# GNN stack, first transformer convolution: the subtraction of edge-count rows moves from VectorE to GpSimd

## The chip, the cores and the metric

The kernel runs on one core of one Trainium2 chip. The metric is the device time of one execution in microseconds, taken as the median of several runs. Engines are named as in the profile: PE is TensorE, DVE is VectorE, ACT is ScalarE, POOL is GpSimd and SP is SyncE, which here only issues DMA.

## The reference, cut to what matters

Four graph layers run one after the other on 3125 nodes with 64 features and 100,000 edges. The part that the change touches is the first of four transformer convolutions of the second layer:

```python
logits = jnp.sum(q[dst] * k[src], axis=-1) / jnp.sqrt(jnp.asarray(d, h.dtype))
m = jax.ops.segment_max(logits, dst, num_segments=n)
e = jnp.exp(logits - m[dst])
s = jax.ops.segment_sum(e, dst, num_segments=n)
a = e / s[dst]
agg = jax.ops.segment_sum(a[:, None] * v[src], dst, num_segments=n)
return agg + h @ Ws + bs
```

Edges between the same two nodes have the same logit, so the kernel works with a dense matrix instead: for every target node and every source node it needs the logarithm of the number of edges between them, adds it to the score `q . k`, and takes a softmax over all 3125 sources.

## The kernel before

**The count matrix.** An earlier phase has written running counts to DRAM (`prefix`): one row of 3200 floats for each small group of edges. The counts of one target node are the difference of two such rows, the one up to its last edge (`upto`) and the one ahead of its first (`before`). The first convolution (`l == 0`, tiles named `c_...`) makes the logarithms out of them and stores them to DRAM (`logs`); the three later convolutions load them from there.

**Chunks and loops.** The target nodes are handled in 25 chunks of 128 (one node per partition). The first convolution has no hardware loop: `loop` writes `body(c, c)` out 25 times, and each engine has its own program of those bodies. The engines work ahead of each other by fixed distances. In body c:

- PE transposes the exponentials of chunk c in seven groups (`turn`), multiplies them with `v` (`apply`) and computes the scores of chunk c+2 (`look`).
- ACT copies groups 0, 2, 4 and 6 of the transposed chunk out of PSUM (`scalar_even`), takes the logarithm of the counts of chunk c+3 (`scalar_logs`, two halves of 1536 and 1589 columns, ahead of group 2's copy) and the exponentials of chunk c+1.
- DVE copies groups 1, 3 and 5 (`vector_odd`), adds scores and logarithms and takes the maximum for chunk c+2 (`vector_peak`, four pieces, then `vector_neg`), repairs the logarithm of zero for chunk c+3 (`vector_logs`, two halves), and at its end subtracts the two gathered rows of chunk c+4 (`vector_counts`).
- POOL issues the two gathers of each chunk (`pool_counts`): the row `upto` lands in `logs[k]`, one of three buffers, and the row `before` in one of two.
- SP stores the finished logarithms of each chunk to DRAM (`load`).

**What orders them.** The first gather of chunk c waits until all four maxima of chunk c-3 are taken (`peaked`) and its store has landed (`stored`), since both use the same buffer. The second gather waits until the subtraction of chunk c-2 is done (`counted`). ACT's logarithm waits for `counted`, and DVE's repair for `logged`. Every engine runs its program strictly in order.

Of the kernel before, what the change touches and what calls it, by code (L numbers as in the profile page):

```python
# [24 lines left out]
N = 3125  # L25
F = 64
M = 32
NC = -(-N // P)
# [838 lines left out]
HALVES = [(0, 3 * SW), (3 * SW, N)]  # L867
# [4 lines left out]
class Softmax:  # L872
# [80 lines left out]
    def pool_counts(self, pool, upto, before):  # L953

        def gather(c):
            k = c % self.buffers
            if c >= self.buffers:
                pool.wait_ge(self.peaked, (c - self.buffers + 1) * NS)
                pool.wait_ge(self.stored[k], 16 * (c // self.buffers))
            pool.indirect_dma_start(self.logs[k][:, :], None, self.prefix_d,  # L960
                                    bass.IndirectOffsetOnAxis(upto[:, c:c + 1].bitcast(U32), 0)).then_inc(self.upto_in[k], 16)
            if c >= 2:
                pool.wait_ge(self.counted, c - 1)
            pool.indirect_dma_start(self.before[c % 2][:, :], None, self.prefix_d,
                                    bass.IndirectOffsetOnAxis(before[:, c:c + 1].bitcast(U32), 0)).then_inc(self.before_in[c % 2], 16)

        for c in range(NC):
            gather(c)

    def vector_counts(self, dve, c):  # L970
        dve.wait_ge(self.upto_in[c % self.buffers], 16 * (c // self.buffers + 1))
        dve.wait_ge(self.before_in[c % 2], 16 * (c // 2 + 1))
        logs = self.logs[c % self.buffers]
        dve.tensor_tensor(logs[:, 0:N], logs[:, 0:N], self.before[c % 2][:, 0:N], ALU.subtract).then_inc(self.counted, 1)

    def scalar_logs(self, act, c):
        act.wait_ge(self.counted, c + 1)
        for lo, hi in HALVES:
            part = self.logs[c % self.buffers][:, lo:hi]
            act.activation(part, part, ACT.Ln, bias=self.tiny[:, 0:1], scale=float(np.e)).then_inc(self.logged, 1)  # L980

# [122 lines left out]
def conv_phase(nc, io, dram, keep, l):  # L1104

    with phase(nc, f"c{l}") as ph:
# [6 lines left out]
        sm = Softmax(nc, ph, dram, l, ring=3, buffers=3, unroll=3, ahead=2, counts=(l == 0))  # L1113
# [16 lines left out]
        h = keep["x"] if l == 0 else keep["h"]  # L1130

        @block.sync
        def _(sp):
            sp.wait_ge(blank, 1)
            for to, pair in ((wq, "qq"), (wk, "kk"), (wvs, "vs")):
                for lo, of in zip((0, F), pair):
                    sp.dma_start(to[0:F, lo:lo + F], W[of]).then_inc(loaded, 16)
                    sp.dma_start(to[F:AUG, lo:lo + F], row(B[of])).then_inc(loaded, 16)
            sp.dma_start(gain[:, :], row(g_d).to_broadcast([P, F])).then_inc(loaded, 16)
            sp.dma_start(offset[:, :], row(b_d).to_broadcast([P, F])).then_inc(loaded, 16)  # L1140
            sm.load(sp)
# [81 lines left out]
        @block.vector  # L1223
        def _(dve):
            for t in (wq, wk, wvs):
                ins = dve.memset(t[F:P, :], 0.0)
            ins.then_inc(blank, 1)
            dve.memset(hT[F:P, :], 1.0)
            if l == 0:
                dve.memset(sm.tiny[:, :], 1e-18)  # L1230
            sm.vector_fold(dve, keep["ident"])
            dve.wait_ge(turned, 1)
            dve.tensor_copy(hT[0:F, :], flat[0:F, 0:NP]).then_inc(copied, 1)
            dve.wait_ge(mm, 3)
            vs = flat[:, 0:NC * P].rearrange("p (c f) -> p c f", f=P)
            dve.tensor_copy(v[:, :, :], vs[:, :, 0:F]).then_inc(sm.ready, 1)
            dve.tensor_copy(res[:, :, :], vs[:, :, F:P]).then_inc(copied, 1)
            sm.vector_counters(dve)
            if l == 0:
                for c in range(3):  # L1240
                    sm.vector_counts(dve, c)
                for c in range(2):
                    for hf in range(2):
                        sm.vector_logs(dve, c, hf)

            def of_pair(b, lo, m):
                return flat[:, 2 * SW * (b % 2):2 * SW * (b % 2) + m]

            for c in range(2):
                for b in range(NS):  # L1250
                    sm.vector_peak(dve, c, c, b, of_pair, scored)
                sm.vector_neg(dve, c, c)
            if l == 0:
                sm.vector_counts(dve, 3)
                for hf in range(2):
                    sm.vector_logs(dve, 2, hf)

            def body(c, i):

                def peak(b):  # L1260
                    if sm.has(c + 2):
                        sm.vector_peak(dve, c + 2, i + 2, b, of_pair, scored)

                def logs(hf):
                    if l == 0 and sm.has(c + 3):
                        sm.vector_logs(dve, c + 3, hf)

                sm.vector_odd(dve, c, 1)
                peak(0)
                sm.vector_odd(dve, c, 3)  # L1270
                peak(1)
                logs(0)
                sm.vector_odd(dve, c, 5)
                peak(2)
                peak(3)
                if sm.has(c + 2):
                    sm.vector_neg(dve, c + 2, i + 2)
                logs(1)
                sm.vector_out(dve, c, i)
                if l == 0 and sm.has(c + 4):  # L1280
                    sm.vector_counts(dve, c + 4)

            sm.loop(dve, body)
            s = Steps(dve, dv)
            sm.vector_mean(dve, s, agg)
            dve.wait_ge(dv, s.n)
            s.do(dve.tensor_tensor(res[:, :, :], res[:, :, :], agg, ALU.add))
            if l:
                s.do(dve.tensor_tensor(res[:, :, :], res[:, :, :], h[:, :, :], ALU.add))
            norm_vector(dve, s, w, 1, res[:, :, :], agg)  # L1290
            dve.wait_ge(dv, s.n)

            def per_feature(vec):
                return vec[:, :].rearrange("p (o f) -> p o f", o=1).to_broadcast([P, NC, F])

            dve.wait_ge(loaded, 16 * 14)
            s.do(dve.tensor_tensor(agg, agg, per_feature(gain), ALU.mult))
            s.do(dve.tensor_tensor(agg, agg, per_feature(offset), ALU.add))
            s.do(dve.tensor_scalar(keep["h"][:, :, :], agg, 0.0, None, ALU.max))
            if l == 3:  # L1300

                s.do(dve.tensor_tensor(res[:, :, :], keep["x"][:, :, :], keep["h"][:, :, :], ALU.add))
                norm_vector(dve, s, w, 2, res[:, :, :], keep["x"][:, :, :])
# [875 lines left out]
```

## Time and profile before

| | |
|---|---|
| median of 3 runs | 4413.01 us (4412.38 to 4413.6) |
| the profiled execution: time | 4417.68 us |
| the profiled execution: span | 4415.9 us |
| DVE busy over the span | 2988.6 us (68%) |
| PE busy over the span | 2842.1 us (64%) |
| POOL busy over the span | 1820.7 us (41%) |
| mean granted TensorE clock | 0.806 |

The profile's page gives busy times over the whole program, which has eleven phases with barriers between them. The first convolution takes up only the stretch from 1384 to 1866 us, so what the change is worth is to be read from the timeline there. Times in the rows are us from the start of the span. The time lies 1.8 us above the span and 4.7 us above the median of the runs.

### The profile page before, as it was taken

What the parts mean: (1) busy time and instruction counts of PE and PEld (TensorE: products, weight loads), DVE (VectorE), ACT (ScalarE), POOL (GpSimd) and SP (SyncE); (2) the same over time, 40 slices, a digit from 0 to 9 for tenths busy, and PEclk for the clock granted to TensorE, in tenths of its full rate; (3) what the DMA queues carried; (4) which work ended last, traced back from release to release, by engine and by line L of the source; (5) the groups of instructions that cost most, each with busy time, mean ns of one, the idle gap of its engine ahead of it and who ended that gap; (6) DMA issues with size and microseconds to landing.
All of it is one profiled execution on the core that took longest, in us unless ns stands there. A gap on an engine that the chain in (4) does not pass through costs nothing. (4 is left out here: it accounts for less than half of the span.)

```text
span 4415.9 us, 59376 instructions
## 1 busy us (share of the span) xinstructions
PE 2842.1 (64%) x19382; PEld 2072.4 (47%) x19382; DVE 2988.6 (68%) x4550; ACT 1238.1 (28%) x1942; POOL 1820.7 (41%) x1799
## 2 busy tenths in 40 slices
PE   1055555555525577689789789634766767774497
PEld 1033333333313344456556556423656656663365
DVE  9477777777532788746646556627778778784796
ACT  0011111111111577445345345300111111111284
POOL 4577777777740122000000000047777777771000
PEclk9977777777756798899899899855877877877698
DMA  5066666666621688344144134124566556561252
GB/s 186 22 152 169 165 169 176 172 172 166 152 47 76 251 325 316 146 158 159 51 155 159 68 140 160 42 51 90 106 118 119 108 115 123 108 123 36 84 201 88
DMA packets 736961, 598.41 MB, mean 136 GB/s; under 512 B 485479, under 2 KB 675748, under 8 KB 713324
## 3 DMA queue, kind: packets, MB, share of 16 engines
q1 hardware_dynamic: 462650, 389.91, 31.2%
q0 software_dynamic: 62880, 140.49, 11.4%
q10 hardware_dynamic: 211282, 66.03, 6.2%
q8 instruction: 92, 1.51, 0.1%
q14 instruction: 57, 0.47, 0.0%
HBM read 395.62 MB, written 200.61 MB: 135 GB/s over the span
## 5 line engine op out<-in xcount | busy, mean ns | idle before, releaser
L498 POOL DMA_INDIRECT ms_got_s<-table_src,ms_st_src x782 | 798.1, 1021 | 246.3 <-issue 235.8
L1588 POOL DMA_INDIRECT sh_got_s<-sheaf_src,sh_st_src x782 | 772.5, 988 | 243.3 <-issue 237.7
L1067 DVE CUSTOM_DVE_ANT_0 c_xs<-c_pa,c_logs 128x1024 f32<-128x1024 f32 (+1 forms) x400 | 379.2, 968 | 196.3 <-PE c_pa L1178 116.6
L126 POOL DMA_INDIRECT spread<-dst_tab,first_idx x25 | 24.3, 970 | 1131.6 <-DVEq L100 1124.3
L1011 PE MATMUL c_pa<-c_esT,c_v 128*64 128x128 f32 (+1 forms) x5000 | 400.9, 287 | 85.9 <-DVE c_esT L1081 59.4
L1770 PE MATMUL sh_pin<-ident,sh_term 128*128 128x128 f32 x3200 | 416.5, 298 | 24.9 <-DVEq L1686 24.9
L1770 PEld LDWEIGHTS sh_pin<-ident,sh_term 128*128 128x128 f32 x3200 | 414.1, 215 | 26.4 <-DVEq L1686 26.4
L1011 PEld LDWEIGHTS c_pa<-c_esT,c_v 128*64 128x64 f32 (+1 forms) x5000 | 278.7, 139 | 224.5 <-issue 119.8
L1178 PE MATMUL c_pa<-c_kT,c_q_st 64*128 64x512 f32 (+1 forms) x800 | 344.4, 552 | 43.1 <-DVE c_peaks L1067 27.6
L993 PE MATMUL c_pa<-ident,c_xs 128*128 128x128 f32 x2500 | 370.7, 287 | 0.0
L1037 ACT ACTIVATE c_xs<-c_xs,c_neg 128x1536 f32<-128x1536 f32 x200 | 317.7, 1589 | 57.9 <-DVE c_neg L1076 57.7
L628 PE MATMUL ms_pc<-ms_hot_l,ms_hot_x 128*125 128x256 bf16 (+1 forms) x1408 | 204.2, 305 | 198.6 <-DVE ms_hot_l L532 198.3
L1181 PE MATMUL c_pa<-c_kT,c_q_st 64*128 64x512 f32 x600 | 327.1, 655 | 0.0
L628 PEld LDWEIGHTS ms_pc<-ms_hot_l,ms_hot_x 128*125 128x125 bf16 x1408 | 168.3, 176 | 326.1 <-issue 326.0
L549 DVE TENSOR_TENSOR ms_sums<-ms_pc,ms_sums 125x256 f32<-125x256 f32 x704 | 297.6, 423 | 27.7 <-DVE ms_run_max L573 9.6
L993 PEld LDWEIGHTS c_pa<-ident,c_xs 128*128 128x128 f32 x2500 | 276.6, 143 | 71.3 <-issue 71.1
L1031 ACT ACTIVATE c_esT<-c_pa 128x512 f32<-128x512 f32 (+1 forms) x400 | 203.9, 513 | 374.2 <-PE c_pa L993 373.5
L1081 DVE COPY c_esT<-c_pa 128x512 f32<-128x512 f32 x300 | 206.7, 689 | 135.8 <-PE c_pa L993 135.4
L1786 PE MATMUL sh_pout<-ident,sh_run 128*128 128x128 f32 x400 | 86.9, 357 | 235.0 <-ACT sh_out_t L1849 235.0
L1681 DVE TENSOR_TENSOR sh_term<-sh_got_s,sh_pin 128x2048 f32<-128x2048 f32 x104 | 230.9, 2281 | 0.9
L1178 PEld LDWEIGHTS c_pa<-c_kT,c_q_st 64*128 64x128 f32 x800 | 139.5, 195 | 185.2 <-issue 135.1
L1701 DVE TENSOR_TENSOR_SCAN sh_run<-sh_cont,sh_run,sh_pin 128x512 f32<-128x512 f32 x100 | 128.0, 1280 | 107.7 <-PE sh_pin L1770 104.0
(365 smaller groups left out, 5016.4 us busy)
## 6 DMA issues: line engine op xcount, KB each, us to landing
c_logs<-logs SPq DMA_DIRECT2D x75, 1562.5 KB, 6.5
prefix<-ms_sums SPq DMA_DIRECT2D x44, 1792.0 KB
logs<-c_logs SPq DMA_DIRECT2D x25, 1562.5 KB, 7.9
at_logs<-logs SPq DMA_DIRECT2D x25, 1562.5 KB
runs<-ms_out_t ACTq DMA_DIRECT2D x200, 128.0 KB
sh_cont<-cont SPq DMA_DIRECT2D x100, 256.0 KB
sums<-sh_out_t ACTq DMA_DIRECT2D x100, 256.0 KB
ms_seq<-in_dst_seq SPq DMA_DIRECT2D x200, 64.1 KB
```

Source lines behind the costliest of these rows:

```text
L498: pool.indirect_dma_start(got_s[u][:, i, q, :], None, dram["table_src"], bass.IndirectOffsetOnAxis(st_src[u][:, i, q:q + 1].bitcast(U32), ...
L549: dve.tensor_tensor(sums[u][:, at:at + 2, :], pc[j % 4][0:ND5 * HI, 2 * g:2 * g + 2, :], base.to_broadcast([ND5 * HI, 2, LOW]), ALU.add).t ...
L628: ins = pe.matmul(pc[j % 4][0:ND5 * HI, i:end, :], hot_x[k % 2][:, 4 * h + i, 0:ND5 * HI], hot_l[k % 2][:, 4 * h + i, :].rearrange("p (o n ...
L993: ins = pe.transpose(self.pa[0:m, 4 + g % 3, P * j:P * j + P], self.xs[i % self.ring][:, P * k:P * k + m], ident)
L1011: ins = pe.matmul(self.pa[lo:lo + F, 7, 0:P], self.v[0:m, k, :], self.esT[0:m, k, :], start=(k < 2), stop=(k >= NC - 2), tile_position=(0, ...
L1037: act.activation(part, part, ACT.Exp, bias=self.neg[i % self.unroll][:, 0:1], accum_out=self.parts[:, ds(c * 2 + h, 1)]).then_inc(self.exp ...
L1067: dve.tensor_tensor_reduce(xs[:, lo:lo + m], scores(b, lo, m), logs[:, lo:lo + m], 1.0, -3e38, ALU.add, ALU.max, self.peaks[:, b:b + 1]).t ...
L1178: ins = pe.matmul(pa[:, 2 * (b % 2), 0:min(m, SW)], q[0:F, :], kT[0:F, lo:lo + min(m, SW)], start=True, stop=True, tile_position=(0, 0))
L1181: ins = pe.matmul(pa[:, 2 * (b % 2) + 1, 0:m - SW], q[F:P, :], kT[F:P, lo + SW:lo + m], start=True, stop=True, tile_position=(F, 0))
L1588: pool.indirect_dma_start(got_s[r][:, 4 * i + k, :], None, dram["sheaf_src"], bass.IndirectOffsetOnAxis(st_src[u][:, i, k:k + 1].bitcast(U ...
L1681: s.mark(dve.tensor_tensor(terms[k][:, :, :].rearrange("p t (a h) -> p t a h", a=4), got_s[r][:, :, 2 * H16 + H16 * b:2 * H16 + H16 * (b + ...
L1770: ins = pe.matmul(pin[j % 2][:, P * (i % 4):P * (i % 4) + P], term[:, 4 * i + 2 * k:4 * i + 2 * k + 2, :].rearrange("p t f -> p (t f)"), k ...
```

## The change

The subtraction of chunk c leaves DVE's program and goes into POOL's, in the two halves that ACT uses; `counted` now counts halves, and ACT's logarithm waits for its own half alone. POOL's program becomes: gathers of chunk 0, then for each c the gathers of chunk c+1, and behind them the subtraction of chunk c. Buffers, shapes, DMAs and everything on PE and SP stay as they are.

```diff
             if c >= 2:
-                pool.wait_ge(self.counted, c - 1)
+                pool.wait_ge(self.counted, 2 * c - 2)
             pool.indirect_dma_start(self.before[c % 2][:, :], None, self.prefix_d,
                                     bass.IndirectOffsetOnAxis(before[:, c:c + 1].bitcast(U32), 0)).then_inc(self.before_in[c % 2], 16)
 
+        def subtract(c):
+            pool.wait_ge(self.upto_in[c % self.buffers], 16 * (c // self.buffers + 1))
+            pool.wait_ge(self.before_in[c % 2], 16 * (c // 2 + 1))
+            for lo, hi in HALVES:
+                logs = self.logs[c % self.buffers][:, lo:hi]
+                pool.tensor_tensor(logs, logs, self.before[c % 2][:, lo:hi], ALU.subtract).then_inc(self.counted, 1)
+
+        gather(0)
         for c in range(NC):
-            gather(c)
-
-    def vector_counts(self, dve, c):
-        dve.wait_ge(self.upto_in[c % self.buffers], 16 * (c // self.buffers + 1))
-        dve.wait_ge(self.before_in[c % 2], 16 * (c // 2 + 1))
-        logs = self.logs[c % self.buffers]
-        dve.tensor_tensor(logs[:, 0:N], logs[:, 0:N], self.before[c % 2][:, 0:N], ALU.subtract).then_inc(self.counted, 1)
+            if c + 1 < NC:
+                gather(c + 1)
+            subtract(c)
 
     def scalar_logs(self, act, c):
-        act.wait_ge(self.counted, c + 1)
-        for lo, hi in HALVES:
+        for h, (lo, hi) in enumerate(HALVES):
+            act.wait_ge(self.counted, c * 2 + h + 1)
             part = self.logs[c % self.buffers][:, lo:hi]
             act.activation(part, part, ACT.Ln, bias=self.tiny[:, 0:1], scale=float(np.e)).then_inc(self.logged, 1)
```

DVE's calls of `vector_counts` go: three ahead of chunk 0's maxima, one for chunk 3 ahead of the loop, and the one at the end of each body.

What that does to POOL's program, from where it enters the first convolution, before (`c_logs` is the buffer that takes the row `upto`, `c_before` the other; each pair of rows is one chunk's two gathers):

```order
L1143 UNCONDITIONAL_BRANCH
L960 DMA c_logs<-prefix,upto 128x3200
L964 DMA c_before<-prefix,upto_before 128x3200
L960 DMA c_logs<-prefix,upto 128x3200
L964 DMA c_before<-prefix,upto_before 128x3200
L960 DMA c_logs<-prefix,upto 128x3200
L964 DMA c_before<-prefix,upto_before 128x3200
```

And after, at the same place:

```order
L1147 UNCONDITIONAL_BRANCH
L960 DMA c_logs<-prefix,upto 128x3200
L964 DMA c_before<-prefix,upto_before 128x3200
L960 DMA c_logs<-prefix,upto 128x3200
L964 DMA c_before<-prefix,upto_before 128x3200
L972 TENSOR_TENSOR c_logs<-c_logs,c_before 128x1536
L972 TENSOR_TENSOR c_logs<-c_logs,c_before 128x1589
L960 DMA c_logs<-prefix,upto 128x3200
L964 DMA c_before<-prefix,upto_before 128x3200
L972 TENSOR_TENSOR c_logs<-c_logs,c_before 128x1536
L972 TENSOR_TENSOR c_logs<-c_logs,c_before 128x1589
```

The two halves of a subtraction now stand behind the gathers of the next chunk, and this goes on to chunk 24, whose subtraction has no gather ahead of it.

DVE's program before, at the seam between two bodies of the loop (L1067 is a piece of the maximum, L986 the second half of the repair, L1085 the copy of the sums, L1081 the copy of group 1 of the next body):

```order
L1067 ISA c_xs,c_peaks<-c_pa,c_logs 128x53
L1067 ISA c_peaks 128x1
L1073 TENSOR_REDUCE c_neg<-c_peaks 128x1
L1076 TENSOR_SCALAR c_neg<-c_neg 128x1
L986 SCALAR_TENSOR_TENSOR c_logs<-c_logs 128x1589
L1085 COPY c_sums<-c_pa 128x128
L974 TENSOR_TENSOR c_logs<-c_logs,c_before 128x3125
L1081 COPY c_esT<-c_pa 128x512
```

The same seam after (the line numbers of DVE's functions are four higher):

```order
L1071 ISA c_xs,c_peaks<-c_pa,c_logs 128x53
L1071 ISA c_peaks 128x1
L1077 TENSOR_REDUCE c_neg<-c_peaks 128x1
L1080 TENSOR_SCALAR c_neg<-c_neg 128x1
L990 SCALAR_TENSOR_TENSOR c_logs<-c_logs 128x1589
L1089 COPY c_sums<-c_pa 128x128
L1085 COPY c_esT<-c_pa 128x512
```

The 3125-column subtraction between the copy of the sums and the next body's first copy is gone from DVE; nothing else on it moves.

## Rows read from the trace of the kernel before

**Rows 1.** Busy us (x instructions) of PE, PEld, DVE, ACT, POOL; granted clock; DMA share; GB/s.

```profile
1465.00:1818.00 353.00, 263.77 (x1992) 169.90 (x1994) 294.80 (x397) 243.66 (x292) 70.36 (x44) 0.88 0.81 312
```

**Rows 2.** Waits, stretch 1442 to 1820: total us, times, longest.

```profile
ACT c_logs L980 <- DVE c_logs L974: 94.2, 25, 12.6
```

**Rows 3.** Timeline of one body: start, duration, engine, line, operation, [idle before].

```profile
1634.92 0.15 DVE L1076 TENSOR_SCALAR c_neg<-c_neg 128x1 f32<-128x1 f32 x1
1634.97 0.94 POOL L960 DMA_INDIRECT c_logs<-prefix,upto  x1 [9.94 <-DVE c_peaks L1067]
1634.99 1.82 DVE L986 SCALAR_TENSOR_TENSOR c_logs<-c_logs 128x1589 f32<-128x1589 f32 x1
...
1636.21 1.41 POOL L964 DMA_INDIRECT c_before<-prefix,upto_before  x1 [0.30 <-issue]
...
1636.94 3.40 DVE L974 TENSOR_TENSOR c_logs<-c_logs,c_before 128x3125 f32<-128x3125 f32 x1
...
1640.37 3.09 ACT L980 ACTIVATE c_logs<-c_logs,c_tiny 128x1536 f32<-128x1536 f32 x2 [3.14 <-DVE c_logs L974]
...
1643.36 0.57 ACT L1031 ACTIVATE c_esT<-c_pa 128x512 f32<-128x512 f32 x1
...
1643.99 0.66 PE L1011 MATMUL c_pa<-c_esT,c_v 128*64 128x128 f32 x8 [1.32 <-ACT c_esT L1031]
...
1648.88 0.15 DVE L1076 TENSOR_SCALAR c_neg<-c_neg 128x1 f32<-128x1 f32 x1
```

**Rows 4.** Timeline of the body ahead of that one.

```profile
1618.40 0.15 DVE L1076 TENSOR_SCALAR c_neg<-c_neg 128x1 f32<-128x1 f32 x1
...
1624.25 3.09 ACT L980 ACTIVATE c_logs<-c_logs,c_tiny 128x1536 f32<-128x1536 f32 x2 [3.10 <-DVE c_logs L974]
...
1627.88 1.12 PE L1011 MATMUL c_pa<-c_esT,c_v 128*64 128x128 f32 x8 [0.81 <-ACT c_esT L1031]
```

**Rows 5.** Timeline, DVE: first and last of the 22 L1076 of bodies 0 to 21.

```profile
1499.47 0.15 DVE L1076 TENSOR_SCALAR c_neg<-c_neg 128x1 f32<-128x1 f32 x1
...
1816.20 0.15 DVE L1076 TENSOR_SCALAR c_neg<-c_neg 128x1 f32<-128x1 f32 x1
```

**Rows 6.** Groups by line and form, POOL: busy us, mean ns of one.

```profile
L222 POOL TENSOR_SCALAR_AFFINE_SELECT ident<-ident 128x128 f32<-128x128 f32 x1 | 0.3, 283 | 0.3 <-POOL ident L219 0.3
...
L219 POOL MEMSET ident<- 128x128 f32 x1 | 0.2, 204 | 0.3 <-POOLq L2145 0.3
...
L2145 POOL MEMSET const-float32-1.0<- 128x1 f32 x1 | 0.1, 101 | 0.0
```

**Rows 7.** Busy times by stretch, as in the first group: two stretches.

```profile
1626.50:1632.50 6.00, 5.19 (x28) 3.06 (x27) 3.94 (x5) 5.93 (x9) 0.00 (x0) 0.50 1.01 404
1642.50:1648.50 6.00, 4.31 (x45) 2.90 (x43) 5.09 (x8) 5.97 (x9) 0.00 (x0) 1.00 1.01 430
```

**Rows 8.** Timeline, body 0, PE: after the longest gap.

```profile
1490.34 1.12 PE L1011 MATMUL c_pa<-c_esT,c_v 128*64 128x128 f32 x8 [9.99 <-DVE c_esT L1081]
```

**Rows 9.** Timeline, DVE: the start of the convolution.

```profile
1440.28 1.81 DVE L1237 COPY c_res<-c_pa 128x1600 f32<-128x1600 f32 x1
...
1455.73 3.42 DVE L974 TENSOR_TENSOR c_logs<-c_logs,c_before 128x3125 f32<-128x3125 f32 x1 [6.99 <-DMA c_before<-prefix,upto_before]
...
1459.06 6.87 DVE L986 SCALAR_TENSOR_TENSOR c_logs<-c_logs 128x1536 f32<-128x1536 f32 x4
...
1465.84 1.22 DVE L1067 CUSTOM_DVE_ANT_0 c_xs<-c_pa,c_logs 128x1024 f32<-128x1024 f32 x1
...
1470.95 0.15 DVE L1076 TENSOR_SCALAR c_neg<-c_neg 128x1 f32<-128x1 f32 x1
```

**Rows 10.** The line L964: us from issue to landing of its 25 gathers.

```profile
DMA to landing us min/median/max: 10.0/14.3/15.7
```

**Rows 11.** Timeline: a repair's second half, and the gather that waited for a store.

```profile
1604.52 1.82 DVE L986 SCALAR_TENSOR_TENSOR c_logs<-c_logs 128x1589 f32<-128x1589 f32 x1
...
1620.51 0.94 POOL L960 DMA_INDIRECT c_logs<-prefix,upto  x1 [13.36 <-DMA logs<-c_logs]
```

More of the change, by code:

```diff
@@ L1239, in _ @@
             if l == 0:
-                for c in range(3):
-                    sm.vector_counts(dve, c)
                 for c in range(2):
@@ L1253, in _ @@
             if l == 0:
-                sm.vector_counts(dve, 3)
                 for hf in range(2):
@@ L1279, in body @@
                 sm.vector_out(dve, c, i)
-                if l == 0 and sm.has(c + 4):
-                    sm.vector_counts(dve, c + 4)
             sm.loop(dve, body)
```

## The prediction, made before the changed kernel ran

> **What bounds the stage now.** I looked first at busy times of the first convolution's loop, then at the waits in it, then at the timeline of two neighbouring bodies. The busy times [rows 1] show nobody full: DVE works 294.8 of 353 us (84%), PE 75%, ACT 69%, the DMA engines 81%, POOL 20%. That invites moving 3.4 us per chunk from DVE to POOL. The waits say something else: ACT's logarithm waited for DVE's subtraction in all 25 chunks, 94.2 us [rows 2]. So the subtraction is ahead of everything, and what counts is when it ends, not who is busy.
>
> The timeline shows the ring that closes once per body. I call T the start of DVE's L1076, where the maxima of a chunk are done. In one body [rows 3], T = 1634.92. DVE subtracts at T+2.02, ACT's first logarithm starts at T+5.45 and its two halves take 3.09 us, ACT copies group 2 at T+8.44, PE goes on at T+9.07 (1643.99), and PE's remaining transposes and the last scores bring the next T at 1648.88: 5.45 + 3.62 + 4.89 = 13.96 us. In the body ahead of it [rows 4] the same three pieces are 5.85 + 3.63 + 7.04 = 16.52 us. The last piece differs because of TensorE's clock: granted 0.50 (1.2 GHz) in one, 1.00 (2.4 GHz) in the other [rows 7], and the same eight products take 1.12 against 0.66 us [rows 3, 4]. Over bodies 0 to 21 the mean is (1816.20 - 1499.47) / 21 = 15.08 us [rows 5], about half of each kind.
>
> **The change in the loop.** In body b, the subtraction that ACT needs next is that of chunk b+4. POOL must now issue the gathers of chunk b+5 ahead of it, and their first waits for the maxima of chunk b+2, which is T itself: L960 was released and started at T+0.05 [rows 3]. So the subtraction can't use the time before T, although its own rows landed long ago, and it starts behind two gathers instead of behind one repair:
>
> - L960 runs from T+0.05; L964 starts at T+1.29 and ends at T+2.70, held by DVE's repair L986, which ends at T+1.89 [rows 3]. With the 0.30 us that stand between the two gathers, the subtraction starts at T+3.0, where DVE's started at T+2.02.
> - Its price on POOL has no row here. The nearest are [rows 6]: writing 128 columns costs 204 ns and one column 101, so 0.81 ns per column; reading one input and writing costs 283 ns, so 1.43. One input thus adds 0.62, and two give an estimate of 2.05 ns per column and 0.1 us fixed: 3.25 us for 1536 columns and 3.36 for 1589. The bounds: 0.81 ns (as if reads were free), 2.8 us together, and 2.86 ns (twice a one-input operation), 9.1 us together. I take 2.05, since it is worked out from the difference that an input makes.
> - The halves end at T+6.25 and T+9.61. ACT takes its second logarithm at T+9.7, where in the row it came at T+6.95 (1.5 us behind the first). From there to PE are 3.62 - 1.5 = 2.12 us: PE resumes at T+11.8.
> - From there to the next T it is 4.89 us at the full clock and 7.04 at half.
>
> The GPSIMD Engine Reference of the Trainium skill, section "Performance versus the Vector engine", has measured the two-input operation on 2048 fp32 columns at 4497 ns. That is an estimate of 3.37 and 3.49 us for the two halves; by it the sum would be 5 us longer.
>
> Which clock? PE's first half of the body no longer waits for DVE's copy of group 1, since DVE reaches it 3.4 us sooner. So PE is through with its early work at about T+4.9 and then idles until T+11.8, one gap of 7 us. The bodies before had gaps of 2.3 and 1.3 us and fell to 1.2 GHz about every second time. After the only long gap of the loop, 9.99 us, PE ran the eight products in 1.12 us, the low level [rows 8]. I take the low level in every body: T to T is 11.8 + 7.04 = 18.9 us.
>
> What is not on the ring: DVE loses 25 subtractions of 3.4 us, and gets idle time for it. The gathers and the store are no nearer: a gather issued at T+1.3 lands 14.3 us later [rows 10], at T+15.6, and is needed only at T+21.9; a store released at 1606.34 had landed by 1620.51 [rows 11], 14.2 us, so at T+16.1 against T+18.9. The table load of ACT and its wait for DVE disappear in its own wait.
>
> **The first chunks gain.** POOL can subtract chunks 0 and 1 while DVE waits for the projections. DVE is free at 1442.09; its four repairs take 6.87 us, then the maxima of chunk 0 begin at 1449.0 instead of 1465.84 and end 5.1 us later at 1454.1 [rows 9]. It had been held by the subtraction of chunk 2, itself 6.99 us late for its gather. Now POOL issues chunk 3's gathers at 1454.1 to 1456.8, subtracts chunk 2 until 1463.5, and chunk 3 as soon as its rows land: 1455.4 + 14.3 = 1469.7, so until 1476.4. Then 0.1 + 2.12 + 7.04 give the T of body 0 at 1485.7, 13.8 us ahead of 1499.47.
>
> **The last interval gains a little.** From T of body 20 on no gather is ahead of chunk 24's subtraction. It starts at its landing, T(19)+15.6, ends at T(19)+22.2, that is T(20)+3.4, and PE resumes at T(20)+5.6; with 4.89 us (PE has hardly stopped) the interval is about 11 us.
>
> **The sum.** 20 intervals x 18.9 + 11 = 389 against 316.7 us: +72. Less 13.8: +58. On the profiled execution's 4417.68 us that is 4476, and on the median of the runs, 4.7 us lower, 4413 + 58 = **4471 us**. The later convolutions load finished logarithms and don't change.
>
> **Rivals.**
>
> *The clock stays as it is or better.* If PE keeps 2.4 GHz, an interval is 11.8 + 4.89 = 16.7, twenty are 334, and the T of body 0 comes 2.15 us sooner: 334 + 11 - 317 - 16 = +12, or 4425. With half of the bodies low it is +35, 4448. For it speaks that half of the bodies before ran high; against it, that the gap is three times as long.
>
> *POOL is slower, or the two engines shut each other out.* At 2.86 ns per column an interval grows by 2.5 us, +50 more: 4520. The same comes out if POOL's reads wait for the two maxima pieces of 1.22 us each that DVE now runs at T+3 to T+6.3 (+2.4 per body). That DVE and POOL do collide, the row of L964 shows: 1.41 us, ending 0.8 behind DVE's repair, where L960, started ahead of it, took 0.94 [rows 3]. The repair's first half would in turn wait for POOL's second half, until T+9.6, and be done at T+11.4, ahead of its next user; that costs nothing. SBUF — State Buffer of the Trainium skill, section "Who interferes with whom", has such a lock for VectorE instructions with two SBUF inputs and not for those with one; the maxima read one input from PSUM, which by that page takes this half of the rival away.
>
> *Faster.* If POOL subtracts at DVE's rate (3.40 us for 3125 columns, 1.09 ns), the halves end at T+4.7 and T+6.4, and PE resumes at T+8.6, which makes an interval of 13.5 us at the full clock and 15.7 at half. The store holds the 13.5 back: it lands at T+16.1, and the gather that needs it leads on to the T after next, so two intervals are at least 16.1 + 13.5 and one 14.8. Twenty of these, 11, and a start 17 us ahead: 296 + 11 - 317 - 17 = -27; with 15.7 it is -9; so about 4395. The sign turns where an interval is 16.1 us: at a subtraction of 3.8 us in all if the clock is low, 6.0 if it is high. Against it speaks the difference of the rows of POOL above.
>
> *The move is neutral*: start and tail pay for the loop. It needs just that 16.1 us.
>
> **Chances.** Forecast (18 to 20 us per interval) 0.55; clock half or wholly high 0.19; dearer subtraction or lock 0.13; faster 0.08; neutral 0.05. The range leaves out the faster and neutral cases and the far end of the dear one: 4424 to 4512. A measurement of this kernel tells 0.2% (9 us) from no change. Faster by more than that 0.07, within it 0.05, slower 0.88.
>
> **What would show it.** In the changed profile: L972 on POOL with about 3.3 us per half, starting 3.0 us behind DVE's L1080 and not earlier, though its gathers landed; ACT's L984 waiting for POOL, with a gap between its halves; one PE gap of 7 us per body, released by ACT's copy and followed by a granted clock of 0.5; intervals of 18.9 us, with T of body 0 near 1486. It is wrong if the halves take under 2 us, if PE keeps its clock through the gap, or if the subtraction starts ahead of L960 of the next chunk.

## The result and the profile after

The changed kernel takes 4474.41 us (median of 4 runs, 4468.27 to 4476.31), the kernel before in the same rounds 4413.31 us (4412.38 to 4414.77): a ratio of 1.0136, 95% interval 1.0118 to 1.0153. It is 61 us slower; the prediction had said 58. The profiled execution took 4472.97 us with a span of 4471.2, 55.3 us above the span before.

The timeline of one body of the changed kernel, with the columns of [rows 3] (start, duration, engine, line, operation, idle before). The T of this body is 1642.33.

```profile
1642.33 0.15 DVE L1080 TENSOR_SCALAR c_neg<-c_neg 128x1 f32<-128x1 f32 x1
1642.38 0.95 POOL L960 DMA_INDIRECT c_logs<-prefix,upto  x1 [9.60 <-DVE c_peaks L1071]
1642.40 1.82 DVE L990 SCALAR_TENSOR_TENSOR c_logs<-c_logs 128x1589 f32<-128x1589 f32 x1
...
1643.63 1.41 POOL L964 DMA_INDIRECT c_before<-prefix,upto_before  x1 [0.30 <-issue]
...
1645.06 6.95 POOL L972 TENSOR_TENSOR c_logs<-c_logs,c_before 128x1536 f32<-128x1536 f32 x2
...
1648.56 1.58 ACT L984 ACTIVATE c_logs<-c_logs,c_tiny 128x1536 f32<-128x1536 f32 x1 [3.77 <-POOL c_logs L972]
...
1650.17 3.47 DVE L990 SCALAR_TENSOR_TENSOR c_logs<-c_logs 128x1536 f32<-128x1536 f32 x1 [1.05 <-ACT c_logs L984]
1652.05 1.62 ACT L984 ACTIVATE c_logs<-c_logs,c_tiny 128x1589 f32<-128x1589 f32 x1 [1.91 <-POOL c_logs L972]
1653.58 0.58 ACT L1035 ACTIVATE c_esT<-c_pa 128x512 f32<-128x512 f32 x1
...
1654.20 1.12 PE L1015 MATMUL c_pa<-c_esT,c_v 128*64 128x128 f32 x8 [6.51 <-ACT c_esT L1035]
...
1660.65 0.15 DVE L1080 TENSOR_SCALAR c_neg<-c_neg 128x1 f32<-128x1 f32 x1
```

POOL sat idle for 9.60 us and was released by DVE's maxima at T+0.05, as before. Only behind both gathers, at T+2.73, does it subtract. Its two halves run without a gap to T+9.68, and ACT waits twice, once for each. PE resumes at T+11.87 after 6.51 us of idling, at 1.12 us per eight products (the slower pace of [rows 4]), and the next T comes at 1660.65, 18.32 us after this one. The piece from PE's resumption to the next T is 6.45 us here and 7.36 in the next body.

The waits of the loop, as in [rows 2], show the same chain from the other side:

```profile
POOL c_logs L960 <- DVE c_peaks L1071: 181.4, 20, 9.6
...
PE c_pa L1015 <- ACT c_esT L1035: 132.8, 22, 6.7
ACT c_logs L984 <- POOL c_logs L972: 116.2, 41, 3.9
```

POOL waits for the maxima, ACT for POOL, PE for ACT and, closing the ring, DVE's maxima for PE. Busy times, with the columns of [rows 1] (PE, PEld, DVE, ACT, POOL; granted clock; DMA share; GB/s): the loop, the stretch behind PE's resumption above, and the same in the next body.

```profile
1465.00:1848.00 383.00, 250.16 (x1844) 164.28 (x1839) 232.48 (x330) 228.80 (x270) 188.97 (x82) 0.78 0.70 262
1654.00:1659.00 5.00, 4.80 (x29) 3.04 (x29) 0.69 (x1) 4.93 (x8) 0.00 (x0) 0.62 0.63 269
1672.50:1679.00 6.50, 6.50 (x39) 4.15 (x41) 1.41 (x2) 5.45 (x8) 0.00 (x0) 0.55 0.46 197
```

DVE fell from 84% busy to 61%, just as intended, and everything got slower: nobody was short of DVE. The granted clock of the loop fell from 0.88 to 0.78; in the two stretches above it is 0.62 and 0.55, near the lower of the two levels, where [rows 7] had 0.50 and 1.00 in turn. The eight products at PE's resumption take 1.12 us in all twenty-one bodies from 0 to 20.

First, last but one and last T of bodies 0 to 21 (DVE), which answers [rows 5]:

```profile
1472.79 0.15 DVE L1080 TENSOR_SCALAR c_neg<-c_neg 128x1 f32<-128x1 f32 x1
...
1848.36 0.15 DVE L1080 TENSOR_SCALAR c_neg<-c_neg 128x1 f32<-128x1 f32 x1
...
1863.90 0.15 DVE L1080 TENSOR_SCALAR c_neg<-c_neg 128x1 f32<-128x1 f32 x1
```

Twenty intervals take 375.57 us, 18.78 each (19.22 and 18.33 in turn), where before they took 302.80. The last one takes 15.54 (before 13.93). The price of the subtraction, for which [rows 6] had only an estimate, by shape (busy us, mean ns of one, idle before):

```profile
L972 POOL TENSOR_TENSOR c_logs<-c_logs,c_before 128x1589 f32<-128x1589 f32 x25 | 90.1, 3604 | 0.0
L972 POOL TENSOR_TENSOR c_logs<-c_logs,c_before 128x1536 f32<-128x1536 f32 x25 | 86.3, 3452 | 13.3 <-DMA c_before<-prefix,upto_before 12.8
```

**Where the 55.3 us of the span lie.** I measure the convolution from PE's first transpose in it (before 1384.88, after 1381.74). Up to the T of body 0 it is 23.5 us shorter than before: 5.5 up to the copy of the residual [rows 9], 17.1 from there to the T of chunk 0, and 0.9 from that to the T of body 0. The loop gives back 72.8 in twenty intervals and 1.6 in the last, and the stretch behind it 1.4. That makes +52.2 us. The remaining 3.1 are other phases, which the diff does not touch: the convolution began 3.1 us earlier, and what follows it took 6.2 us longer. In the fourteen traces of this case, whose edits touch neither stretch, the convolution begins anywhere from 1380.1 to 1387.9 us and what follows it takes 2545.5 to 2561.5 us, so 3.1 us are within that scatter and need no cause in the change.

### The profile page after: what moved, and what is told of

It reads as the page before. It is cut to its first block and busy times, and to the rows that moved or that the text cites. A ratio compares the mean times of both kernels' runs of the same rounds, so it can differ in the third digit from the quotient of the medians.

```text
span 4471.2 us, 59401 instructions
## 1 busy us (share of the span) xinstructions
PE 2842.4 (64%) x19382; PEld 2072.4 (46%) x19382; DVE 2943.6 (66%) x4525; ACT 1241.1 (28%) x1942; POOL 1976.9 (44%) x1849
## 5 line engine op out<-in xcount | busy, mean ns | idle before, releaser
L1182 PE MATMUL c_pa<-c_kT,c_q_st 64*128 64x512 f32 (+1 forms) x800 | 351.5, 562 | 26.0 <-DVE c_res L1241 15.5
L1085 DVE COPY c_esT<-c_pa 128x512 f32<-128x512 f32 x300 | 206.6, 689 | 208.2 <-PE c_pa L997 208.0
## 6 DMA issues: line engine op xcount, KB each, us to landing
logs<-c_logs SPq DMA_DIRECT2D x25, 1562.5 KB, 13.5
```

What stands on the lines that cost most here:

```text
L1182: ins = pe.matmul(pa[:, 2 * (b % 2), 0:min(m, SW)], q[0:F, :], kT[0:F, lo:lo + min(m, SW)], start=True, stop=True, tile_position=(0, 0))
```

## The experiments

**Theories.** *Ring*: the subtraction is late because POOL, strictly in order, has the next chunk's gather ahead of it, and that gather waits for the maxima T for want of a free log buffer. Then a fourth buffer must undo the loss, without one instruction moved. *Price*: the subtraction is simply twice as dear on POOL (6.95 against 3.40 us) and lies on the path wherever it stands. *Order*: it is the two gather issues ahead of it that cost, and swapping them would mend it. *Clock*: PE's gap and the low clock behind it make up part. The values of T below are read as above; every ratio is to the kernel before in the same rounds. In those rounds the kernel before took 4416.3 to 4417.9 us, 3 to 5 us more than the 4413 from which the expectations were worked out, so a time that misses its range by up to 5 us says little.

### A fourth log buffer, and the order swapped

Four buffers (the changed kernel; the check on the loop's unrolling is relaxed, since the first convolution has no hardware loop):

```diff
-        sm = Softmax(nc, ph, dram, l, ring=3, buffers=3, unroll=3, ahead=2, counts=(l == 0))
+        sm = Softmax(nc, ph, dram, l, ring=3, buffers=4 if l == 0 else 3, unroll=3, ahead=2, counts=(l == 0))
```

> The changed kernel with four buffers for the logarithms in the first convolution instead of three; the order on POOL stays. Theory A (the ring: the subtraction waits for T because the gathers of the next chunk stand ahead of it and need T for their buffer): those gathers now need the maxima of one chunk earlier, the subtraction starts a whole body before it is wanted, POOL leaves the ring, and an interval falls from 18.8 to 12 to 14.5 us (DMA 12 us, ACT about 11.5, PE about 11): 4340 to 4385 us in all. Theory B (the price: POOL needs 6.9 us where DVE needed 3.4, and this is what is paid): the price is unchanged, the interval stays above 18 us and the time near 4474.

Measured: 4386.06 us, ratio 0.9924 [0.9908, 0.9941], mean interval 14.55 us. The one buffer takes the change from 1.36% slower to 0.76% faster than the kernel before (0.1% is 4.4 us). *Ring* holds and *price* alone is refuted: POOL's halves still take 6.95 us, but they now start well ahead of T (in the body shown below 10.7 us ahead of the T that they used to wait for). The time is 1 us above the range expected, and the interval 0.05 us above its own. Two rows of its timeline show why:

```profile
1598.05 6.95 POOL L972 TENSOR_TENSOR c_logs<-c_logs,c_before 128x1536 f32<-128x1536 f32 x2
...
1599.23 7.40 DVE L990 SCALAR_TENSOR_TENSOR c_logs<-c_logs 128x1536 f32<-128x1536 f32 x1
```

The repair takes 1.8 us by itself. Here it is held until both of POOL's halves are over (1605.00) and ends 1.63 us later. DVE's copy of a transposed group is queued behind it, and PE waited 53.3 us for that copy in this loop. So with the ring cut, the lock between the two engines is the next bound; more on that below.

Subtraction ahead of the gathers:

```diff
         for c in range(NC):
+            subtract(c)
             if c + 1 < NC:
                 gather(c + 1)
-            subtract(c)
```

> The changed kernel with POOL's order turned round: subtraction of chunk c first, then the gathers of chunk c+1. Theory A (the wait for T ahead of the subtraction is the cost, but POOL's strict order is the reason): the wait for T is gone, in its place the next gather is issued only after the subtraction, so landing (10 to 14 us), subtraction (6.9) and issue (2.6) follow each other: 19.5 to 23 us per interval, 4485 to 4560 us. Theory C (the order alone did the harm, without it the move pays): the interval falls below 15 us, and the time below 4413.

Measured: 4497.9 us, ratio 1.0179 [1.0162, 1.0196], interval 19.91 us. *Order* is refuted for three buffers: the swap is another 0.43% slower than the change, 19 us. Its waits:

```profile
POOL c_logs L972 <- DMA c_before<-prefix,upto_before: 176.6, 19, 10.2
```

Now each gather is issued behind a subtraction, and the next subtraction waits for its landing (9.4 to 11.1 us from issue). With three buffers POOL's two kinds of work are late either for T or for DMA.

### The parts of the change, one at a time

The halves alone, still on DVE and at its old place (the kernel before):

```diff
-        logs = self.logs[c % self.buffers]
-        dve.tensor_tensor(logs[:, 0:N], logs[:, 0:N], self.before[c % 2][:, 0:N], ALU.subtract).then_inc(self.counted, 1)
+        for lo, hi in HALVES:
+            logs = self.logs[c % self.buffers][:, lo:hi]
+            dve.tensor_tensor(logs, logs, self.before[c % 2][:, lo:hi], ALU.subtract).then_inc(self.counted, 1)
```

> The kernel before with one part of the change alone: the subtraction stays on DVE, but in two halves, and ACT waits for its own half. By the ring (theory A) ACT's first logarithm starts 1.7 us sooner and its second 1.5 us sooner, so an interval falls from 15.1 to at best 13.6; gather and store, which land 14 us after their issue, hold back part of it: 4385 to 4405 us. If halving does nothing because DVE (13.5 us of work in a body) is full: 4408 to 4415 us.

Measured: 4407.05 us, ratio 0.9977 [0.9967, 0.9988], interval 14.52 us. The halves are worth 0.23%, or 10 us, where the subtraction stood before; the time is 2 us above the range expected. POOL's gather of the row `upto` waited 120.8 us there for stores to land, in nine chunks. The opposite, the whole row as one instruction on POOL:

```diff
-            for lo, hi in HALVES:
-                logs = self.logs[c % self.buffers][:, lo:hi]
-                pool.tensor_tensor(logs, logs, self.before[c % 2][:, lo:hi], ALU.subtract).then_inc(self.counted, 1)
+            logs = self.logs[c % self.buffers][:, 0:N]
+            pool.tensor_tensor(logs, logs, self.before[c % 2][:, 0:N], ALU.subtract).then_inc(self.counted, 2)
```

> The changed kernel without its halving: POOL subtracts the 3125 columns in one instruction and releases both halves at once. Theory A: ACT's first logarithm starts when now its second does, its second 1.55 us later, so PE resumes 1.5 us later and an interval is 20.3 us: 4500 to 4510 us. If halving on POOL costs as much in a second dispatch as it gives: 4470 to 4480.

Measured: 4507.46 us, ratio 1.0203 [1.0186, 1.022], interval 20.4 us, as expected: without the halves the move costs another 0.67%, 30 us. One instruction over 3125 columns took 6.81 us, so cutting it in two costs next to nothing and lets ACT start 3.4 us sooner.

Half of the columns (in each half POOL subtracts only the first 768; the rest of the subtraction is left out):

```diff
-                logs = self.logs[c % self.buffers][:, lo:hi]
+                mid = lo + 768
+                logs = self.logs[c % self.buffers][:, lo:mid]
```

(and the same `lo:mid` for `before`.)

> The changed kernel with POOL subtracting only the first 768 columns of each half (the rest of the counts keeps the gathered row as it is, a part of the computation left out). POOL's subtraction is then 3.4 us per chunk as it was on DVE, in the same place of the order. Theory A (place and price both on the ring): PE resumes at T+8.4 instead of T+11.9, an interval is 15.4 us at the low clock and 13.3 at the full one, held at 14.8 by the store: 4385 to 4405 us. Theory A2 (only the place counts): the start at T+2.7 stays, the time stays near 4474. Theory B (only the price counts): like the kernel before, 4413.

Measured: 4407.87 us, ratio 0.9979 [0.9969, 0.9989], mean interval 15.97 us, between 13.4 and 18.4. With POOL's subtraction at about DVE's price (two pieces of 1.83 us), at the same late place, the loss in the time is gone, though not turned into the gain of four buffers. In the loop it is not all gone: an interval takes 15.97 us against 15.14 in the kernel before and 14.52 with the halves on DVE. The start, 24.7 us shorter than before (89.9 against 114.6 us up to the T of body 0), pays for it. So the price is worth 2.8 us of an interval (18.78 against 15.97) and the late place about 1.5 (15.97 against 14.52), and both are on the ring. The prediction's "faster" rival had the time about right for the low clock (9 us below the kernel before, measured 10), with an interval 0.3 us too short and a start 7.7 us too late; its premise, a POOL as fast as DVE, was not met. The time is 3 us above the range, with POOL waiting 80.3 us for stores.

### The clock

Forty transposes of the identity that nobody reads, in PE's gap:

```diff
                 turn(4)
+                if l == 0 and c < NC - 4:
+                    pe.wait_ge(sm.peaked, (c + 2) * NS + 1)
+                    for _ in range(40):
+                        pe.transpose(pa[:, 0, 0:P], keep["ident"][:, :], keep["ident"][:, :])
                 apply(2)
```

> The changed kernel, with 40 idle transposes of the identity on PE in its gap in each body of the first convolution (into a bank of scores that DVE has just read); they change no result. They take 4.3 us at the full clock and stand where PE waits 6.5 us anyway. Theory A with its clock term (PE falls to 1.2 GHz because of the gap, and that makes 2 us of each interval): PE keeps 2.4 GHz, the stretch from PE's resumption to the next T falls from 6.5 to 7.4 us to 4.9, an interval from 18.8 to 16.8, and the time to 4430 to 4440 us. If the low clock has another cause, or if filling doesn't keep it up: 4474 us or more, since at 1.2 GHz the filler takes longer than the gap.

Measured: 4444.9 us, ratio 1.0057 [1.004, 1.0074], mean interval 17.39 us. Useless work on PE makes the changed kernel 0.79% faster, 35 us. Its timeline in one body, then its busy times over the loop:

```profile
1655.51 4.53 PE L1217 MATMUL c_pa<-ident 128*128 128x128 f32 x40
...
1662.37 0.66 PE L1015 MATMUL c_pa<-c_esT,c_v 128*64 128x128 f32 x8 [2.33 <-ACT c_esT L1035]
...
1667.25 0.15 DVE L1080 TENSOR_SCALAR c_neg<-c_neg 128x1 f32<-128x1 f32 x1
```

```profile
1500.00:1800.00 300.00, 257.99 (x2218) 196.67 (x2216) 196.67 (x273) 186.97 (x223) 163.97 (x69) 0.97 0.75 281
```

The eight products take 0.66 us again and PE's resumption to the next T 4.88 us, as in [rows 3] at full clock. In 14 of the 20 intervals it took 16.8 us from T to T, which is the rival's 16.7. In five the clock fell all the same (granted 0.83 to 0.91 over the interval), and they took 18.3 to 20.5; one took 18.0 at the full clock, since POOL's gather took 2.56 us to issue instead of 0.95. The time is 5 us above the range expected; these six intervals are 12 us over 16.8 together. The clock is thus some 2 us of each interval, and the rest of the loss in the loop is place and price.

### The buffer and the engine, crossed

Four buffers in the kernel before (the same one-line edit as above):

> The kernel before, with four buffers for the logarithms as in the run with four buffers and the subtraction on DVE. Theory A: the ring of the kernel before runs over DVE, ACT and PE and holds no wait for a buffer except a few late landings (16.4 us in all of DVE's waits for its gathers), so it gains 0 to 20 us: 4393 to 4413. If instead the fourth buffer is worth as much here as in the changed kernel, the buffers and not POOL's order were the limit all along: 4340 to 4385.

Measured: 4400.25 us, ratio 0.9961 [0.9949, 0.9973], interval 14.43 us. The kernel before profits from the buffer too, by 0.39% (17 us); the changed one profits by 2.12 points, 94 us. So what the buffer takes away is mostly what the change put in.

Where does the rest of the gain lie? Twenty intervals take 288.6 us in this run and 291.0 with four buffers and the subtraction on POOL: in the loop the move gains nothing even with four buffers. From PE's first transpose to the T of body 0 it is 109.5 us here and 88.7 there. The move's 0.37% (16 us) thus all come from the start, where POOL subtracts the first chunks while DVE waits for the projections, and PE's weights land 4.1 us sooner (told of at the end).

With the halves on DVE as well (the two edits together):

> The kernel before with four buffers and the subtraction in two halves, all on DVE: both small gains together, nothing on POOL but gathers. From the two runs apart (-10 and -17 us): the halves shorten the ring by 1.5 us, the fourth buffer takes away the waits for gathers and stores that had held part of that back. DVE's work of 13.5 us per body is then the floor: an interval of 13.6 to 14.2 us, 4385 to 4397 us. If the two gains are the same gain: 4400.

Measured: 4383.79 us, ratio 0.9925 [0.9912, 0.9939], interval 13.66 us, 1 us better than the range expected. With four buffers and halves DVE and POOL are equals in the whole (0.9925 against 0.9924), but not in its parts: DVE's loop is 0.89 us per interval faster (13.66 against 14.55), POOL's start 18.0 us shorter (88.7 against 106.7).

Then the work shared: DVE subtracts the first half at its old place and POOL the second, behind the next chunk's gathers, with four buffers; each engine counts on a semaphore of its own (`first_counted` is DVE's).

```diff
-            for lo, hi in HALVES:
+            for lo, hi in HALVES[1:]:
                 logs = self.logs[c % self.buffers][:, lo:hi]
...
+        lo, hi = HALVES[0]
+        logs = self.logs[c % self.buffers][:, lo:hi]
+        dve.tensor_tensor(logs, logs, self.before[c % 2][:, lo:hi], ALU.subtract).then_inc(self.first_counted, 1)
...
-            act.wait_ge(self.counted, c * 2 + h + 1)
+            act.wait_ge(self.counted if h else self.first_counted, c + 1)
```

> Four buffers, and the subtraction shared: DVE takes the first half of each chunk at the end of its body as in the kernel before, POOL the second half in the place of the changed kernel. In the run with four buffers and all of it on POOL, DVE's repair (1.75 us alone) took up to 8.3 us, since POOL's two halves ran back to back and held it off. With one POOL half of 3.5 us per chunk DVE can be held off by 3.5 us at most, and DVE has 11.8 us of work: an interval of 13.0 to 14.0 us, 4360 to 4380 us, better than 4386. If the collisions are as many as there (now DVE's half collides too): 4386 to 4400 us.

Measured: 4369.91 us, ratio 0.9892 [0.9877, 0.9907], interval 12.98 us. It is the fastest kernel here that computes the reference, 1.08% (48 us) below the kernel before. Its busy times over the loop:

```profile
1485.00:1744.00 259.00, 208.46 (x1775) 134.21 (x1773) 251.47 (x337) 216.10 (x259) 115.06 (x58) 1.00 0.95 368
```

DVE is busy 97% of the stretch, but its held repairs are among that (a first half takes 3.13 us in the mean where an undisturbed one takes 1.75, about a tenth of an interval). The DMA engines are at 95%, and PE keeps the full clock. Here busy engines are close to being the bound; which of the two it is no run separates. The same split with three buffers:

> The shared subtraction (first half on DVE, second on POOL behind the next chunk's gathers) with three buffers. By the ring: POOL's half starts at T+2.7 and ends at T+6.3, or at T+7.5 if it has to wait until DVE's half (T+2.2 to T+3.9) is done; ACT's second logarithm starts at T+6.4 to T+7.6 where in the kernel before it came at T+6.95. An interval is then 14.5 to 15.7 us and the time 4400 to 4428 us, against 4370 with four buffers. If the share alone made that run fast: 4365 to 4380.

Measured: 4450.07 us, ratio 1.0081 [1.0064, 1.0098], interval 16.54 us: a miss by 22 us. The timeline of a body whose T is 1641.75:

```profile
1643.76 1.74 DVE L987 TENSOR_TENSOR c_logs<-c_logs,c_before 128x1536 f32<-128x1536 f32 x1
...
1644.48 4.46 POOL L974 TENSOR_TENSOR c_logs<-c_logs,c_before 128x1589 f32<-128x1589 f32 x1
...
1648.98 1.62 ACT L993 ACTIVATE c_logs<-c_logs,c_tiny 128x1589 f32<-128x1589 f32 x1 [1.86 <-POOL c_logs L974]
...
1651.13 0.66 PE L1024 MATMUL c_pa<-c_esT,c_v 128*64 128x128 f32 x8 [3.29 <-ACT c_esT L1044]
```

At the late place the two subtractions meet: POOL's starts 1.02 us ahead of the end of DVE's, and 4.46 us is about that plus an undisturbed half of 3.55 (mean 4.16 over the 25). The collision was within what I had allowed: POOL's half ends at T+7.19, against T+7.5 at worst. What I gave too little for is the clock. PE resumes at T+9.38 in this body and needs 6.12 us to the next T; in 15 of the 20 bodies its eight products take 1.12 us, and that stretch is up to 7.37. For the start I had given nothing, and up to the T of body 0 it is 16.0 us longer than in the changed kernel (107.0 against 91.0). What it settles is that sharing alone does not make the version with four buffers fast; with the fourth buffer it adds 0.3 points over either engine alone (0.9892 against 0.9924 and 0.9925).

### The lock

Four buffers, and the repair turned into an operation with one SBUF input (times one, with a sum beside it; the repair itself is left out):

```diff
-        dve.scalar_tensor_tensor(part, part, OFF, part, ALU.mult, ALU.min).then_inc(self.evened, 1)
+        dve.tensor_scalar(part, part, 1.0, None, ALU.mult, ALU.add, accum_out=self.one_in[:, 2 * c + h:2 * c + h + 1]).then_inc(self.evened, 1)
```

> The run with four buffers and the subtraction on POOL, with DVE's repair of the logarithm of zero replaced by a multiplication by one that reads one input (the repair is left out). Lock theory (POOL's subtraction shuts out DVE instructions with two inputs from SBUF): no repair takes over 2 us any more, where it took up to 8.3, an interval falls from 14.55 to 12.5 to 13.5 us, and the time from 4386 to 4345 to 4365. If the long repairs have another cause (the buffer, the DMA, ACT): they stay long, and the time stays within 5 us of 4386.

Measured: 4322.81 us, ratio 0.9789 [0.9774, 0.9804], interval 12.04 us, 22 us better than the range. The two side by side, and the whole group:

```profile
1602.15 1.75 DVE L991 TENSOR_SCALAR_CACHE_REDUCE c_logs<-c_logs 128x1536 f32<-128x1536 f32 x1
1602.36 3.47 POOL L973 TENSOR_TENSOR c_logs<-c_logs,c_before 128x1536 f32<-128x1536 f32 x1 [2.56 <-DMA c_before<-prefix,upto_before]
...
L991 DVE TENSOR_SCALAR_CACHE_REDUCE c_logs<-c_logs x50: 1744/1774/1807, 1431.6 to 1713.7; 128x1536 f32<-128x1536 f32 x25, 128x1589 f32<-128x1589 f32 x25
...
1500.00:1700.00 200.00, 173.86 (x1483) 115.29 (x1483) 159.88 (x300) 182.12 (x216) 144.91 (x66) 0.97 1.00 406
```

All 50 now take 1744 to 1807 ns; with two inputs they took up to 8335, beside the same POOL work. The edit changes the operation along with its inputs. That it is the second input from SBUF fits the others too: beside POOL's halves the maxima (one input from PSUM, one from SBUF) keep their 1.22 us, while POOL's half and DVE's subtraction (two from SBUF) met in the shared run with three buffers. SBUF — State Buffer of the Trainium skill, section "Who interferes with whom", says just this of VectorE instructions with two SBUF inputs, and these runs agree. The DMA engines are then full (share 1.00, 406 GB/s). With three buffers, in the changed kernel:

> The changed kernel, three buffers, with DVE's repair replaced by the one-input multiplication by one (the repair is left out). With three buffers the repair's first half is held off by POOL's second half in every body (3.47 us instead of 1.75), but ends ahead of the work behind it: if that is hidden, only the 0.47 us by which the repair's second half holds off POOL's gather L964 (1.41 against 0.94) come off each interval, and 2.1 us off the last: 18.3 us per interval, 4459 to 4468 us. If the held-off repair is on the path here too, as it is with four buffers: 4425 to 4445.

Measured: 4454.49 us, ratio 1.0084 [1.0067, 1.0101], interval 18.29 us, last interval 11.62. The interval is as expected, 0.49 us below the changed kernel's. The row that the expectation named is

```profile
1641.81 0.95 POOL L965 DMA_INDIRECT c_before<-prefix,upto_before  x1 [0.31 <-issue]
```

It takes 0.95 us where the changed kernel has 1.41. The hold on the repair's first half (3.47 us) costs nothing within the intervals, as the prediction had said, but 3.9 us in the last one, 1.8 more than expected; the time came 4.5 us below the range.

## Why the prediction was right, and where it was off

- **What bounds** was right: the ring of T, gathers, subtraction, logarithm, copy, PE, T. The fourth buffer shows it, since it moves no instruction and only relieves the gathers' waits for a free buffer, and in the changed kernel's loop all twenty of those were for T. That DVE at 84% invited a move and would return nothing was right as well.
- **The start of the subtraction** was forecast at T+3.0 and is T+2.73. I had put 0.30 us between gather and subtraction, as between the gathers; it is 0.02. The gathers themselves and L964's 1.41 us, held by the repair, were as the row had them (shown by the run with one input: 0.95).
- **The price**, 3.25 and 3.36 us, worked out from one-input operations, is 3.45 and 3.51 us in this body (means 3.45 and 3.60 of all 25). That is 0.35 us too little in all, and it cancels with the 0.27 too much ahead of it: the halves end at T+9.68 against T+9.61. The GPSIMD Engine Reference of the Trainium skill, section "Performance versus the Vector engine", by which I had estimated 3.37 and 3.49, was nearer. (The lower bound of 2.8 us for both halves comes to 2.7 by its own figures; nothing hangs on it.)
- **From there to PE**: resumption at T+11.87 against T+11.8, after a gap of 6.5 against 7 us.
- **The clock**: low behind every gap of the loop, as forecast, but in every second body not to the end of the stretch; 6.45 and 7.36 us in turn against 7.04 give the 18.78 against 18.9 us. The filler on PE confirms its size.
- **Both engines shut out**: no such loss here. The maxima keep 1.22 us beside POOL's halves, and POOL's pair takes 6.93 to 6.99 us in all 21 bodies ahead of the last. The repair's first half is held 1.7 us, at a place that does not matter within the intervals.
- **The start of the convolution** failed by 10 us: 13.8 forecast, 23.5 measured. Of the step "the first chunks gain", the part up to chunk 0's T was right (16.8 against 17.1). Two things were missed: 5.5 us ahead of it, which I had not looked for (below), and 4.0 us behind it, where I had put the T of body 0 3.1 us further from that of chunk 0 than before, and it is 0.9 nearer. The two rows below show where the 4.0 come from. The subtraction of chunk 3 starts 13.5 us behind the T of chunk 0 (1445.21), where a landing after 14.3 us would have put it at 15.6, so PE resumes 22.7 us behind that T instead of 24.5 (1.8 us). And PE resumes at the full clock, 0.66 us for the eight products and 4.88 to the T of body 0, where I had taken the 7.04 of the low one (2.2 us).

```profile
1458.73 6.99 POOL L972 TENSOR_TENSOR c_logs<-c_logs,c_before 128x1536 f32<-128x1536 f32 x2
...
1467.91 0.66 PE L1015 MATMUL c_pa<-c_esT,c_v 128*64 128x128 f32 x8 [1.33 <-ACT c_esT L1035]
```

- **The last interval** failed by 4.5 us: 11 forecast, 15.5 measured. The landing was counted rightly, but here the lock strikes, in both directions in turn: the repair's second half waits for the end of POOL's first half (2.49 us instead of 1.82), and POOL's second half for that repair (5.15 instead of 3.5). And PE had its low clock, which I had excluded: its eight products took 1.12 us, at T+8.18. In the run with the one-input repair and three buffers both are absent: PE resumes at T+6.73, the products take 0.66 us, and the interval is 11.62 us. The lock and the clock behind it are thus 3.9 of the 4.5 us. The two rows of the lock:

```profile
1845.78 8.57 POOL L972 TENSOR_TENSOR c_logs<-c_logs,c_before 128x1536 f32<-128x1536 f32 x2 [6.08 <-DMA c_before<-prefix,upto_before]
...
1848.43 2.49 DVE L990 SCALAR_TENSOR_TENSOR c_logs<-c_logs 128x1589 f32<-128x1589 f32 x1
```

So the sum is better than its parts, and that is luck: the mechanism and the size of the loop were right, the start and the last interval were not, and they cancel in part. Measured less forecast, the start is 9.7 us shorter and the twenty intervals 2.4 (72.8 against 75.2); the last interval is 4.5 longer, the stretch behind the loop 1.4 and the other phases 3.1, neither of which I had counted. That leaves 3.1 us, +55.3 against +58.5 on the profiled execution, where the start alone was off by three times as much.

## What to carry to other kernels

In an engine's strict order, work put behind a prefetch inherits the prefetch's wait for a buffer: before moving compute onto the queue that issues gathers, ask what the gather ahead of it waits for, and give it one more buffer. The same move costs 1.36% with three buffers and gains 0.37% with four (0.9924 against 0.9961), and that gain lies in the start, not in the loop. So look at a move's worth in each stage by itself. And an engine's busy share says what it could bound, not what it does; read which wait closes the ring first.

## What the runs showed of the hardware beyond that

**The lock can last over back-to-back instructions.** With four buffers and the subtraction on POOL, nine of the 25 first halves of the repair (two SBUF inputs) took 7.0 to 8.34 us. The one shown at 1599.23 began beside POOL's first half, waited through both and ended 1.63 us behind the second. In the last interval of the changed kernel the repair that began beside the first half went between the two (2.49 us); what decides this no run shows. In the other direction POOL's half waited through DVE's subtraction (4.46 us), and the issue of a gather through DVE's repair (1.41 against 0.95 us with one input).

**Small loads landed late while gathers filled the DMA engines.** Of the 5.5 us at the start, 4.9 are PE's wait for weights that SP loads, while POOL's gathers keep the DMA engines busy (share 0.86 in that wait, before and after). PE's first projection, before and after:

```profile
1410.18 7.65 PE L1161 MATMUL c_pa<-c_esT,c_wq 128*128 128x512 f32 x14 [19.78 <-DMA c_offset<-in_L_gnn_ln_b]
```

```profile
1402.09 7.19 PE L1165 MATMUL c_pa<-c_esT,c_wq 128*128 128x512 f32 x14 [15.98 <-DMA c_offset<-in_L_gnn_ln_b]
```

From PE's first transpose of the convolution that is 25.3 us before and 20.4 after. It goes with the number of gathers (128 rows of 3200 floats, 1.6 MB each) that POOL can issue before its first wait: 24.6 to 25.3 us with five, in the four kernels that subtract on DVE alone; 20.3 to 21.5 with four, in the nine in which POOL subtracts behind the next chunk's gathers; and 13.5 with two, in the one where the subtraction comes first. The bytes agree: 333 GB/s over the 25.1 us up to the projection before are 8.4 MB, and five gathers are 8.2; 336 GB/s over 20 us after are 6.7 MB, and four are 6.6. No run varied this number by itself, so that the loads landed behind the gathers' bytes is an inference from these figures.
